# Two-layer graph network: gathered rows scaled on ScalarE, one near product of 256 columns per tile, 128 head groups

## What was changed

`HEAD` goes from 124 to 128, so there are 263 slots in place of 267, and 512 head tiles in place of 496. The division of the head tiles into chunks is now the one with the fewest chunks over a number of reaches, and of these the one whose smallest chunk is largest. ScalarE no longer scales the one-hot: it waits for the gathered rows and scales them in place by the weight of their edge, and in a slot it does so behind its copy of the near sums, not ahead of it. Attributes and rows lie side by side in one buffer, so that a single product per tile, with the unscaled one-hot, covers the 128 columns of both. The ring of gathered rows goes from 5 slots to 4, as that of the attributes. The loads of x signal on five semaphores instead of one.

```diff
--- before.py
+++ after.py
@@ -23,14 +23,13 @@
 
 
 
-HEAD = 124
+HEAD = 128
 EARLY = 8
 LAG = 10
 UNIT = 3
 SPAN = UNIT * P
 RS = 4 * SPAN
-ROWS_RING = 5
-ATTR_RING = 4
+RING = 4
 HEAD_ATTR_RING = 2
 TILE_RING = 3
 TILE_BANKS = 4
@@ -48,6 +47,7 @@
 LAST_TILES = 16
 X_LOAD = 7
 X_EARLY = 5
+X_SEMS = 5
 X_SLOTS = (9, 20)
 
 
@@ -128,16 +128,21 @@
         at = u * SPAN
         return at if at < BOUND else BOUND + (at - BOUND) % RS
 
-
-    chunk_first = [0]
-    for t in range(1, TILES + 1):
-        lo, hi = chunk_first[-1] / SLOTS, t / SLOTS
-        nodes = middle(hi) - middle(lo)
-        edges = (hi - lo) * GROUP
-        slack = 4.0 * sqrt(edges) * (2 * N / E) * (hi * GROUP / E) + 1.5
-        if nodes + slack > REACH:
-            chunk_first.append(t - 1)
-    chunk_first.append(TILES)
+    def chunks_of(reach):
+
+        firsts = [0]
+        for t in range(1, TILES + 1):
+            lo, hi = firsts[-1] / SLOTS, t / SLOTS
+            nodes = middle(hi) - middle(lo)
+            count = (hi - lo) * GROUP
+            slack = 4.0 * sqrt(count) * (2 * N / E) * (hi * GROUP / E) + 1.5
+            if nodes + slack > reach:
+                firsts.append(t - 1)
+        return [*firsts, TILES]
+
+
+    chunk_first = min((chunks_of(REACH - 0.25 * k) for k in range(64)),
+                      key=lambda firsts: (len(firsts), -min(b - a for a, b in zip(firsts, firsts[1:]))))
     CHUNKS = len(chunk_first) - 1
     chunk_of = [c for c in range(CHUNKS) for _ in range(chunk_first[c], chunk_first[c + 1])]
 
@@ -380,11 +385,11 @@
         lane_t = sbuf("lane_t", [P, HEAD, SLOTS])
         key_t = sbuf("key_t", [P, HEAD, SLOTS])
         parts_t = sbuf("parts_t", [P, PARTS, HEAD, SLOTS])
-        attr_sb = sbuf("attr_sb", [P, ATTR_RING, SLOTS, D])
-        rows = sbuf("rows", [P, ROWS_RING, SLOTS, D])
+
+        edges = sbuf("edges", [P, RING, 2, SLOTS, D])
+        attr_sb, rows = (edges[:, :, k, :, :] for k in range(2))
         head_attr = sbuf("head_attr", [P, HEAD_ATTR_RING, SLOTS, D])
         onehot = sbuf("onehot", [P, 2, SLOTS, NEAR])
-        weighted = sbuf("weighted", [P, 2, SLOTS, NEAR])
         attr_onehot = sbuf("attr_onehot", [P, 2, SLOTS, NEAR])
         staged = sbuf("staged", [P, 2, 3, D])
         places = sbuf("places", [P, 2, P])
@@ -497,7 +502,7 @@
         rows_zeroed = sem("rows_zeroed")
         planes_zeroed = sem("planes_zeroed")
         tail_zeroed = sem("tail_zeroed")
-        x_loaded = sem("x_loaded")
+        x_loaded = [sem(f"x_loaded{i}") for i in range(X_SEMS)]
         area_zeroed = sem("area_zeroed")
         A_zeroed = sem("A_zeroed")
         temps_done = sem("temps_done")
@@ -523,9 +528,9 @@
         widest_ready = sem("widest_ready")
         widest_summed = sem("widest_summed")
         wide_known = sem("wide_known")
-        attr_loaded = [sem(f"attr_loaded{i}") for i in range(ATTR_RING)]
+        attr_loaded = [sem(f"attr_loaded{i}") for i in range(RING)]
         head_attr_loaded = [sem(f"head_attr_loaded{i}") for i in range(HEAD_ATTR_RING)]
-        gathered = [sem(f"gathered{i}") for i in range(ROWS_RING)]
+        gathered = [sem(f"gathered{i}") for i in range(RING)]
         onehot_ready = sem("onehot_ready")
         weighted_ready = sem("weighted_ready")
         near_ready = sem("near_ready")
@@ -572,12 +577,10 @@
         ZEROED = 24
         WIDE_SLOT = 18
         FIRST_COLS = slice(HEAD_COLS, HEAD_COLS + EARLY * SLOTS)
-        X_LOADS = X_PARTS + 1
-
-        def x_loads_for(blocks):
-
-            k = -(-blocks // X_LOAD)
-            return k + 1 if k == X_PARTS else k
+
+        def wait_for_x(engine, k):
+
+            engine.wait_ge(x_loaded[k % X_SEMS], 16 * (k // X_SEMS + 1) + (16 if k == X_PARTS - 1 else 0))
 
         STORES = [16 * sum(1 for u in order if set_of[u] == k) for k in range(3)]
         STORES[2] += 16
@@ -605,7 +608,7 @@
 
         def attr_count_of(i):
 
-            return 16 * sum(attr_loads(j) for j in range(i % ATTR_RING, i + 1, ATTR_RING))
+            return 16 * sum(attr_loads(j) for j in range(i % RING, i + 1, RING))
 
 
         buffers = (s1, x1, s1[:, :, :].rearrange("p c d -> p (c d)"), hT,
@@ -619,7 +622,7 @@
         last_buffers = (attr_sb[:, 0, 0:2, :], attr_sb[:, 0, 2:4, :], attr_sb[:, 1, :, :].rearrange("p c d -> p (c d)"),
                         attr_sb[:, 2, :, :].rearrange("p (k c) d -> p k (c d)", k=HALVES), attr_sb[:, 3, :, :],
                         [near_ps, group_ps, chunk_ps, near_ps, group_ps])
-        assert ATTR_RING == 4 and TILE_BANKS == 4
+        assert RING == 4 and TILE_BANKS == 4
 
         def unit(u):
 
@@ -687,7 +690,7 @@
 
             def load_attr(i):
 
-                to, semaphore = attr_sb[:, i % ATTR_RING, :, :], attr_loaded[i % ATTR_RING]
+                to, semaphore = attr_sb[:, i % RING, :, :], attr_loaded[i % RING]
                 if i < EARLY:
                     sp.dma_start(to.rearrange("p s d -> p (s d)"), attr_groups[HEAD + i]).then_inc(semaphore, 16)
                     return
@@ -704,7 +707,7 @@
                 sp.dma_start(head_attr[:, a % HEAD_ATTR_RING, :, :].rearrange("p s d -> p (s d)"), attr_groups[a]
                              ).then_inc(head_attr_loaded[a % HEAD_ATTR_RING], 16)
 
-            for i in range(ATTR_RING):
+            for i in range(RING):
                 load_attr(i)
             for a in range(HEAD_ATTR_RING):
                 load_head_attr(a)
@@ -723,9 +726,9 @@
                     sp.wait_ge(temps_done, 1)
                 lo, hi = k * X_LOAD, min((k + 1) * X_LOAD, BLOCKS - 1)
                 sp.dma_start(x_res[:, lo:hi, :], x[lo * P:hi * P, :].rearrange("(h p) d -> p h d", p=P)
-                             ).then_inc(x_loaded, 16)
+                             ).then_inc(x_loaded[k % X_SEMS], 16)
                 if k == X_PARTS - 1:
-                    sp.dma_start(x_res[0:LAST_ROWS, BLOCKS - 1, :], x[(BLOCKS - 1) * P:N, :]).then_inc(x_loaded, 16)
+                    sp.dma_start(x_res[0:LAST_ROWS, BLOCKS - 1, :], x[(BLOCKS - 1) * P:N, :]).then_inc(x_loaded[k % X_SEMS], 16)
 
             def store(u):
 
@@ -743,7 +746,7 @@
                     a = attr_of(i)
                     if a is not None and a + HEAD_ATTR_RING < HEAD:
                         load_head_attr(a + HEAD_ATTR_RING)
-                    j = i + ATTR_RING
+                    j = i + RING
                     if j < NS:
                         if HEAD + j == FULL:
                             sp.wait_ge(tail_zeroed, 2)
@@ -793,14 +796,14 @@
 
             def gather(i):
 
-                wait(pool, near_ready, i - ROWS_RING + 1)
+                wait(pool, near_ready, i - RING + 1)
                 if HEAD + i == FULL:
                     pool.wait_ge(tail_zeroed, 2)
                 for c in range(SLOTS):
                     if lines(i, c):
-                        pool.indirect_dma_start(rows[:, i % ROWS_RING, c, :], None, x,
+                        pool.indirect_dma_start(rows[:, i % RING, c, :], None, x,
                                                 bass.IndirectOffsetOnAxis(ap=src_s[:, i, c:c + 1], axis=0)
-                                                ).then_inc(gathered[i % ROWS_RING], 16)
+                                                ).then_inc(gathered[i % RING], 16)
 
             pool.wait_ge(first_src_loaded, 16)
             for i in range(EARLY):
@@ -1092,8 +1095,8 @@
 
                 i = NS - 1
                 at = lines(i, 2)
-                for ring, buffer in ((ATTR_RING, attr_sb), (ROWS_RING, rows)):
-                    V.memset(buffer[:, i % ring, 2:4, :], 0.0).then_inc(tail_zeroed, 1)
+                for buffer in (attr_sb, rows):
+                    V.memset(buffer[:, i % RING, 2:4, :], 0.0).then_inc(tail_zeroed, 1)
 
             def make_keys(k):
 
@@ -1280,14 +1283,15 @@
                     split_biases()
                 if i == WIDE_SLOT + 1:
                     keep_wide()
-                if i == NS - 1 - max(ROWS_RING, ATTR_RING) + 1:
-                    dve.wait_ge(near_ready, NS - min(ROWS_RING, ATTR_RING))
+                if i == NS - RING:
+                    dve.wait_ge(near_ready, NS - RING)
                     zero_tail()
                 if i - 6 in unit_at:
                     residual_1(unit(unit_at[i - 6]))
                 if i - 1 in unit_at:
                     if unit_at[i - 1] == order[0]:
-                        dve.wait_ge(x_loaded, 16 * X_LOADS)
+                        for k in range(X_PARTS - X_SEMS, X_PARTS):
+                            wait_for_x(dve, k)
                     residual_0(unit(unit_at[i - 1]))
                 if i < NS:
                     add_tiles(tiles_in[i][0] + 1, tiles_in[i][1])
@@ -1364,10 +1368,11 @@
 
             def weigh(i):
 
-                act.wait_ge(onehot_ready, i + 1)
-                for s in range(SLOTS):
-                    ins = S.activation(weighted[:, i % 2, s, :], onehot[:, i % 2, s, :], ACT.Copy,
```

(29 more changed lines are left out.)

## The computation

```python
# x (12500, 128); src, dst (200000,), dst sorted; edge_attr (200000, 128); weight (200000,)
h = x @ w
agg = segment_sum(weight[:, None] * h[src], dst, 12500)
x = layernorm(x + relu(agg + b))
agg1 = segment_sum(edge_attr, dst, 12500)
out = concatenate([x, agg1], axis=1)
x = layernorm(x + relu(out @ W1.T + b1) @ W2.T + b2)
```

## Baseline

| | before |
|---|---|
| time, median of 3 runs | 1404.72 us (1404.27 to 1405.18) |
| profiled execution, own time | 1406.57 us |
| its span | 1404.8 us |
| PE / PE weight loads busy | 1255.4 us (89%) / 868.7 us (62%) |
| VectorE busy | 997.0 us (71%) |
| ScalarE busy | 771.8 us (55%) |
| GpSimd busy | 1050.0 us (75%) |
| DMA packets, bytes | 217717, 190.86 MB |
| granted TensorE clock, mean | 0.945 |

### One profiled run, no edit

The page is one execution under the profiler, slowest core; times in us unless marked ns, Lnnn a source line. Parts: engine busy times, 40 slices in busy tenths (PEclk is TensorE's granted clock), DMA queues, the critical chain, the costliest instruction groups (busy, mean ns, idle before and its releaser), DMA issues.

```text
span 1404.8 us, 42093 instructions
## 1 busy us (share of the span) xinstructions
PE 1255.4 (89%) x14312; PEld 868.7 (62%) x14312; DVE 997.0 (71%) x3458; ACT 771.8 (55%) x2349; POOL 1050.0 (75%) x1073
## 2 busy tenths in 40 slices
PE   3478799998988999999999998999999999999775
PEld 1355567665656656665666675675666677677544
DVE  5887678887865896668868675767768766775344
ACT  7935455646563565645645564565655656664332
POOL 7777777777777777777777777777777777777771
PEclk9557999999999999999999999999999999999988
DMA  6466766555555555555533433443443334344441
GB/s 203 118 189 183 208 173 170 163 159 145 163 160 153 151 164 158 163 161 157 155 110 109 109 110 105 110 113 112 109 114 105 110 108 115 106 110 118 117 113 35
DMA packets 217717, 190.86 MB, mean 136 GB/s; under 512 B 25346, under 2 KB 183024, under 8 KB 217504
## 3 DMA queue, kind: packets, MB, share of 16 engines
q1 hardware_dynamic: 181908, 116.05, 27.9%
q0 software_dynamic: 34144, 70.00, 19.4%
q10 hardware_dynamic: 1452, 2.10, 0.5%
HBM read 181.64 MB, written 6.40 MB: 134 GB/s over the span
## 4 chain that ended last, share of the span: by engine, by line
PE 40%; POOL 28%; issue 12%; DVE 9%; DMA 5%; ACT 5%; DVEq 1%; ACTq 1%
POOL rows L801 28%; PE chunk_ps L1654 11%; PE tile_ps L1639 10%; DMA rows<-in_x_dram,src_s 3%; PE near_ps L1614 3%; PE dense_ps L1678 2%; PE group_ps L1594 2%; PE near_ps L1626 2%; PE group_ps L1604 2%; PE dense_ps L1695 2%; DMA head_attr<-in_attr_dram 2%; PE dense_ps L1705 2%; DVE keys L1107 1%; DVE stats L1168 1%; DVE lanes L1103 1%
## 5 line engine op out<-in xcount | busy, mean ns | idle before, releaser
L801 POOL DMA_INDIRECT rows<-in_x_dram,src_s x1067 | 1048.8, 983 | 326.2 <-issue 318.3
L1639 PE MATMUL tile_ps<-keys,lanes 128*128 128x392 bf16 (+3 forms) x2148 | 406.1, 318 | 22.2 <-DVE keys L1107 12.2
L1394 ACT ACTIVATE big<-tile_ps 128x294 f32 (+3 forms) x716 | 311.9, 464 | 188.5 <-PE tile_ps L1639 172.5
L1369 ACT ACTIVATE weighted<-onehot,weight_s 128x32 f32<-128x32 f32 x1068 | 255.1, 310 | 199.3 <-DVE onehot L875 189.6
L1654 PE MATMUL chunk_ps<-big 128*64 128x128 f32 x4508 | 334.1, 284 | 0.0
L1103 DVE SCALAR_TENSOR_TENSOR lanes<-ramp,lane_t,parts_t 128x384 bf16<-128x384 f16 x496 | 301.6, 608 | 0.0
L1654 PEld LDWEIGHTS chunk_ps<-big 128*64 128x64 f32 x4508 | 243.1, 138 | 92.2 <-issue 91.6
L1639 PEld LDWEIGHTS tile_ps<-keys,lanes 128*128 128x128 bf16 x2148 | 193.3, 103 | 143.4 <-issue 44.1
L1128 DVE TENSOR_TENSOR area<-area,group_ps 128x128 f32 (+11 forms) x267 | 86.7, 325 | 239.0 <-PE group_ps L1604 231.0
L1378 ACT ACTIVATE staged<-near_ps 128x256 f32<-128x256 f32 (+1 forms) x267 | 114.2, 428 | 192.7 <-PE near_ps L1626 186.1
L1118 DVE TENSOR_TENSOR big<-big,tile_ps 128x98 f32 x473 | 155.1, 328 | 84.5 <-ACT big L1394 75.9
(11 more groups left out here) (206 smaller groups left out, 1026.5 us busy)
## 6 DMA issues: line engine op xcount, KB each, us to landing
attr_sb<-in_attr_dram SPq DMA_DIRECT2D x1032, 64.0 KB
head_attr<-in_attr_dram SPq DMA_DIRECT2D x124, 256.0 KB
rows<-in_x_dram,src_s POOLq DMA_INDIRECT x1067
big<-in_x_dram SPq DMA_DIRECT2D x13, 448.0 KB
out_dram<-hT SPq DMA_DIRECT2D x30, 192.0 KB
attr_sb<-in_attr_dram SPq DMA_DIRECT2D x8, 256.0 KB
plane_i<-in_dst_dram ACTq DMA_DIRECT2D x1, 780.0 KB, 7.0
plane_i<-in_src_dram SPq DMA_DIRECT2D x1, 780.0 KB, 7.2
```

Source lines behind the costliest of these rows:

```text
L801: pool.indirect_dma_start(rows[:, i % ROWS_RING, c, :], None, x, bass.IndirectOffsetOnAxis(ap=src_s[:, i, c:c + 1], axis=0)).then_inc(gath ...
L1369: ins = S.activation(weighted[:, i % 2, s, :], onehot[:, i % 2, s, :], ACT.Copy, scale=weight_s[:, i, s:s + 1])
L1394: S.activation(A[:, half_of[c], :, bass.ds(at + (node + skip), n - skip)], product[:, :, skip:n], ACT.Copy).then_inc(tile_copied, 1)
L1639: ins = T.matmul(tile_ps[v % TILE_BANKS][:, 0:n * BLOCKS], lanes[:, k % TILE_RING, r, :], keys[:, k % TILE_RING, node * BLOCKS:(node + n) ...
```

## On the chip

The edit cost 4.2% of the run time.

The changed kernel takes 1463.34 us (median of 4 runs, 1461.37 to 1466.31) against 1404.57 us of the kernel before, run beside it: a ratio of 1.042, 95% interval 1.0399 to 1.044. It is 58.8 us slower. The profiled execution took 1461.91 us, its span is 1460.1 us.

What follows compares the result with a forecast made beforehand. TensorE was to replace GpSimd as the bound: 1384 us if GpSimd still bounded, plus 15 us of TensorE work sticking out, less 7 us given back, makes 1392 us, range 1381 to 1409.

Steps and rivals of the forecast that it cites:

- GpSimd sets the pace before, and 16 gathers saved are 20.5 us: GpSimd's gathers: 1367.1 of 1404.8 us; four slots fewer save 16 x 1.281 = 20.5 us, giving 1384 if GpSimd still bounded.
- All but 15 us of TensorE's added 41 us would hide in its 46 us of waits for gathered rows, less the 20 us by which GpSimd runs ahead: TensorE: some 41 us of added work against 46 us of waits less 20; about 15 us stick out.
- the two chunks at 29 us: TensorE's contraction: 25 chunks for 23, each 334.1 / 23 = 14.5 us, adding 29 us.
- the 16 tiles at 18 us: TensorE's head tiles: 16 more, six matmuls each at 0.189 us, adding 18 us.
- The earlier copy of the near sums would give back a little: ScalarE's copy after the near product: together with fewer weight loads, it may give back 5 to 10 us.
- The merged product streams the same columns, fewer weight loads give something back: TensorE's near product: same columns streamed; fewer weight loads, with the earlier near-sums copy, may give back 5 to 10 us.
- ScalarE's 80 us more would be off the path: ScalarE's scaling, 32 to 128 columns: about 80 us more, off the path unless waiting for a gather holds up tile copies.
- The ring of four should do: Ring of gathered rows: four slots suffice, as GpSimd waited only 6.7 us before, though heavy slots even out less well.
- The way to the slower side: TensorE's added 41 us find no gaps and ScalarE, awaiting late gathers, starves it of tile banks: about 1412 us; slower 0.19.

## Review

### Why the prediction was wrong

The forecast was 1392 us, 0.9% faster; the kernel takes 1463.3 us. The main cause is that the change takes the pace of the slots from GpSimd and leaves it with TensorE, which had too little room for the head's added work, and that the new order on ScalarE then delays TensorE: GpSimd waited 6.7 us for near products before and 93.7 us after. In the first 800 us SyncE, whose issues grew much longer with 128 head groups, shares that pace, for a cost that no run isolated. The 58.8 us split into four parts, taken from runs and their differences, each open by some 3 us and the last by more:

- 128 head groups in place of 124, with the near path of the kernel before (one-hot scaled, two products per tile, five slots of rows): 20.2 us (1427.2 us against 1407.0 us).
- Rows scaled in place of the one-hot, one merged product and a ring of four, with the old order on ScalarE and 124 head groups: 11.8 us (1417.5 against 1405.7). By the traces 7.8 us of it lie behind the last gather. The loads of x on five semaphores are in this part too.
- The scaling behind the copy of the near sums, with 124 head groups: 9.1 us, as all of the change but the head groups costs 20.9 us (1427.9 against 1407.0).
- The new near path with its order and the 128 head groups together: 17.7 us more than their sum. With 128 head groups the same order costs 26.0 us: with the scaling ahead of the copy the kernel took 1439.7 us, 32.8 us more than the kernel before beside it (1407.0), against 58.8 us for the whole change. With the old order, the head costs 21.0 us (32.8 less 11.8), nearly what it costs on the old path. So it is this order that costs more with the head, 26.0 us in place of 9.1.

Point by point:

**GpSimd sets the pace before, and 16 gathers saved are 20.5 us.** Right as a reading of the kernel before: gathers and issue came to 1367 of 1405 us. With 128 groups they came to 1323 us plus waits, and it no longer was the pace.

**All but 15 us of TensorE's added 41 us would hide in its 46 us of waits for gathered rows, less the 20 us by which GpSimd runs ahead. This step failed first.** The counts (two chunks, 16 tiles) were right. The added work was put too high: the two chunks at 29 us, where the busy time of the contraction grew by 16.0 us, the 16 tiles at 18 us, where theirs grew by 16.2 us. With 128 head groups and the old near path TensorE was busy for 26.1 us more. That is less than 41 us, and still it didn't fit: the waits for rows fell from 46.0 to 1.6 us, but TensorE's idle time fell only by 5.6 us, from 149.4 to 143.8, and the span grew by the other 20.5 us. Waits for head attributes (9.9 to 35.9 us) and for VectorE (18.5 to 23.7 us) took their place. Idle time under one releaser isn't slack: an engine that arrives earlier waits for the next one.

With 400 of the contraction products left out, as many as the two chunks brought, the time came back by 11.9 of the 20.2 us. The gathers show that this gain came after about 800 us: the 600th gather ended less than 2 us earlier for it, the 1000th 13 us earlier. In the first part, where the head attributes are loaded, leaving products out bought next to nothing. There SyncE was issuing transfers for 264 of the 300 us from 400 to 700 (161 us before the change). With the products left out it was 279 us, and its issues made up 65% of the chain of that stretch. A third buffer for head attributes took away about 6 us on the new path. The prediction had no term for SyncE. How much of the 20.2 us is its share stays open.

**The earlier copy of the near sums would give back a little. This is the step that failed by most.** The prediction counted the order, with the fewer weight loads, as a gain of 5 to 10 us, for the copy alone. What it does to all that stands behind it wasn't looked at. Once the near product is copied, ScalarE scales four tiles (about 1.2 us) before it turns to the copies for the dense layers and the rest of the tile banks. Ahead of the copy, the scaling falls into time in which ScalarE waits for the near product anyway; behind it, it starts when TensorE has just gone on and will soon ask for those copies. TensorE's waits for them went from 9.7 to 35.1 us, and back to 12.1 us with the scaling ahead of the copy. ScalarE waited 133.9 us for near products in that order and 203.2 us in the changed one: the order moved its idle time ahead of its work. The cost comes late: with 128 head groups the two orders are 1 us apart at the 600th gather (808 and 809 us) and 19 us apart at the last (1406 and 1425 us), where most dense products stand and TensorE is the pace.

**The merged product streams the same columns, fewer weight loads give something back.** The first half was right, the second gave nothing: three sets of eight products took 0.79 us before, two sets take 0.79 us after. The Trainium skill (TensorEngine Tiling (Array Packing), Key Properties) says that different tiles of the array can execute loads and products in parallel. The trace agrees: eight near products with 32 columns of weights and 128 columns of data took 0.22 us, 27 ns apiece, where the contraction products, with 64 columns of weights and as much data, took 57 ns apiece:

```profile
712.38 2.99 PE chunk_ps L1654 x52
```

**ScalarE's 80 us more would be off the path.** The size was right: 310 to 390 ns for one, 771.8 to 847.8 us in all, 76.0 us more. The place was half right: with the old order and 124 head groups all of scaling, merging and ring cost 11.8 us together, and in the new order the scaling stood in TensorE's way; a share of busy time of 58% says nothing on where in the slot the work falls.

**The ring of four should do.** Right: with five slots in place of four the changed kernel takes 1464.7 us against 1463.3, 57.7 us extra against 58.8.

**The way to the slower side** was named as TensorE finding no gaps in its heavy middle and ScalarE waiting for late gathers, at 1412 us. The first half is what happened, behind 800 us above all. The second isn't: ScalarE waited 2.4 us for gathers after the change. Its price, 7 us over the kernel before, was far too small: it lacked the order on ScalarE, which costs more once TensorE has become the pace, and the transfers of head attributes.

### What to carry to other kernels

Where two engines are within a few per cent of each other, a cut in the first is worth only what the second can follow, and the second's waits on the first aren't slack: expect most of them to come back under another name. Count the engine that issues the transfers among those that can become the pace. An instruction that depends on late data may still stand best ahead of a wait, since there it fills idle time; put behind the wait it delays all that the engine does for others. Ask of each engine in order what stands behind the moved work, not only what it overtakes, and take a merged matmul's gain from the pace in the chain, not from busy time.

### What the runs showed of the hardware

Issuing a transfer from SyncE took much longer with 128 head groups. The median of the 124 or 128 issues of head attributes (min, median, max ns; first and last start us), in the kernel before and in the changed one:

```profile
L704 SPq DMA_DIRECT2D head_attr<-in_attr_dram x124: 328/332/2659, 5.0 to 693.5; - x124
```

```profile
L707 SPq DMA_DIRECT2D head_attr<-in_attr_dram x128: 327/1433/2615, 4.7 to 750.7; - x128
```

All kernels with 124 groups have about 331 ns, and every one with 128, on either near path, with two or three buffers, 1428 to 1468 ns. The kernel before has long issues of them too, above all while it loads x (1.07 to 1.82 us each from 119 to 149 us). From 400 to 700 us SyncE issues for 159 to 171 us in the kernels with 124 groups and for 264 to 284 us in those with 128, and its issues entered the chain (13% in the changed kernel). With 128 groups and the old near path, the packets of that queue took 29.0% of 1425.3 us, 413 us of each of the 16 engines, for the same 116.05 MB that took 27.9% of 1404.8 us, 392 us, before. Whether the addresses of the two streams, the place of the buffers or the time at which TensorE releases them is behind it wasn't tried, so the cause stays open. A third buffer, which took TensorE's wait for head attributes from 43.1 to 10.5 us, left the long issues as they were and made the kernel about 6 us faster.
